# Splitting the experts' weights beside the first causal stage's heads, and loading the first value weights a stage ahead

**Profile.** The page is one execution under the profiler, slowest core; times in us unless marked ns, Lnnn a source line. Parts: engine busy times, 40 slices in busy tenths (PEclk is TensorE's granted clock), DMA queues, the critical chain, the costliest instruction groups (busy, mean ns, idle before and its releaser), DMA issues. The chain is left out here.

```text
span 2083.3 us, 31489 instructions
## 1 busy us (share of the span) xinstructions
PE 1831.8 (88%) x8522; PEld 1495.0 (72%) x8522; DVE 1373.3 (66%) x4175; ACT 1032.5 (50%) x2461; POOL 620.2 (30%) x1048
## 2 busy tenths in 40 slices
PE   7664478999899898998999987999899998999898
PEld 6553366778777786777777776777677776777787
DVE  5999984443999974443899994443699995454311
ACT  2665544552566553552567652554366753455111
POOL 0666631221344331220234430221133441122022
PEclk9887689999999999999999998999999999999899
DMA  4344523311223203210222223220133221320164
GB/s 144 133 151 151 186 92 132 102 41 49 80 89 103 93 29 132 94 59 26 84 92 89 89 64 121 72 82 11 61 105 107 89 82 51 123 81 31 63 220 155
DMA packets 87145, 195.71 MB, mean 94 GB/s; under 512 B 10352, under 2 KB 37744, under 8 KB 86960
## 3 DMA queue, kind: packets, MB, share of 16 engines
q1 hardware_dynamic: 84272, 191.47, 27.5%
q10 hardware_dynamic: 2688, 2.11, 0.3%
HBM read 165.62 MB, written 27.92 MB: 93 GB/s over the span
## 5 line engine op out<-in xcount | busy, mean ns | idle before, releaser
L547 PE MATMUL bank<-tT_hi,wgu 128*128 128x512 f32 x800 | 290.5, 423 | 19.7 <-ACT act_g L565 10.4
L1239 DVE BATCH_NORM_STATS2 bn_True<-r_True 128x6 f32<-128x512 f32 x432 | 268.9, 692 | 3.2 <-ACT r_True L1086 3.2
L854 POOL TENSOR_SCALAR r_True<-R_True,tau_True 128x256 f32<-128x256 f32 x432 | 198.0, 478 | 181.3 <-DVE tau_True L1266 181.3
L1086 ACT ACTIVATE r_True<-R_True,neg_tau_True 128x256 f32<-128x256 f32 x432 | 179.4, 498 | 90.2 <-DVE tau_True L1266 90.2
L530 POOL TENSOR_TENSOR act_g<-act_g,cwB 128x512 f32<-128x512 f32 x88 | 112.3, 1276 | 342.8 <-ACT act_g L565 342.8
L1528 POOL TENSOR_SCALAR prob_rest<-prob_rest,rinv_rest 128x128 f32<-128x128 f32 x192 | 100.2, 541 | 369.3 <-DVE rinv_rest L1723 369.3
L909 PE MATMUL bank<-fold_G,wT_True 128*128 128x256 f32 x768 | 176.1, 382 | 26.5 <-ACT R_True L1075 17.0
L547 PEld LDWEIGHTS bank<-tT_hi,wgu 128*128 128x128 f32 x800 | 153.1, 191 | 59.6 <-DVE hidden L573 13.2
L1075 ACT ACTIVATE R_True<-bank,one_less_max_True 128x256 f32<-128x256 f32 x288 | 112.1, 472 | 161.9 <-DVE one_less_max_True L1219 161.9
L557 PE MATMUL bank<-wd,hidden 128*128 128x256 f32 x800 | 190.2, 381 | 1.2 <-DVE hidden L573 1.2
L909 PEld LDWEIGHTS bank<-fold_G,wT_True 128*128 128x128 f32 x768 | 143.0, 190 | 52.5 <-ACT R_True L1075 22.2
(11 more groups left out here) (277 smaller groups left out, 3870.0 us busy)
## 6 DMA issues: line engine op xcount, KB each, us to landing
wgu<-halves SPq DMA_DIRECT2D x100, 512.0 KB, 3.4
halves<-parts SPq DMA_DIRECT2D x49, 512.0 KB, 2.9
first_w<-halves SPq DMA_DIRECT2D x32, 512.0 KB, 3.2
wd<-in_wd SPq DMA_DIRECT2D x100, 128.0 KB, 3.4
whole<-in_units SPq DMA_DIRECT2D x49, 256.0 KB, 3.4
wv_rest<-halves SPq DMA_DIRECT2D x12, 1024.0 KB, 5.8
w_odd_rest<-halves SPq DMA_DIRECT2D x24, 512.0 KB, 3.6
cwB<-cw_dram SPq DMA_DIRECT2D x32, 256.0 KB, 3.8
```

Of the source, the lines that this page charges most:

```text
L547: last = pe.matmul(self.ps[bank[which]][:, :], self.wgu[:, n % BUFS, w, which, c, :], t[:, c, :], start=(i == 0), stop=(i == len(terms) - 1))
L854: last = pool.tensor_scalar(r[:, i, j, e, :], R[:, pair[i], j, e, :], BIG, tau[:, i, 2 * j + e:2 * j + e + 1], ALU.min, ALU.max)
L1086: last = act.activation(r[:, i, j, e, :], R[:, pair[i], j, e, :], ACT.Relu, bias=neg_tau[:, pair[i], 2 * j + e:2 * j + e + 1])
L1239: dve.bn_stats(bn[:, k % 2, i, j, :], r[:, i, j, :, :].rearrange("p e n -> p n e")).then_inc(m.stats_done, 1)
```

**Starting point.**

| what | value |
| --- | --- |
| median of 3 runs | 2086.21 us (2083.38 to 2091.26) |
| the profiled execution's own time | 2085.12 us |
| span of the profiled execution | 2083.3 us |
| TensorE matmuls busy | 1831.8 us (88%) |
| VectorE busy | 1373.3 us (66%) |
| ScalarE busy | 1032.5 us (50%) |
| GpSimd busy | 620.2 us (30%) |
| units loaded for the split | 49 loads of 256 KB, 3.4 us to landing |
| their parts stored | 49 stores of 512 KB, 2.9 us to landing |
| value weights of the later causal stages | 12 loads of 1024 KB, 5.8 us to landing |

**Task.**

```python
def _L0_attn_ref(hidden, memory, ...):
    ...
    for _ in range(NUM_STEPS):                       # 3 steps, 8 heads, 256 memory rows
        scores = jnp.einsum('bhsd,hnd->bhsn', xi, K) * beta
        w = entmax15(scores)
        xi = jnp.einsum('bhsn,hnd->bhsd', w, V)
    ...
def _L0_ffn_ref(hidden_states, ...):
    h = rmsnorm(x, ln1_w)
    q, k, v = (h @ wq), (h @ wk), (h @ wv)           # 16 heads of 128
    ...
    x = x + ao                                       # causal softmax attention @ wo
    h = rmsnorm(x, ln2_w)
    ...                                              # softmax router, top 6 of 16 experts
    g = jnp.einsum('td,eid->eti', t, eg_w)
    u = jnp.einsum('td,eid->eti', t, eu_w)
    hh = jax.nn.silu(g) * u
    routed = jnp.einsum('eti,edi,te->td', hh, ed_w, cw)
    ...                                              # and a shared expert of width 352
x = x + _L0_attn_ref(_layernorm(x), ...)
x = x + _L0_ffn_ref(_layernorm(x), ...)
```

**Patch.** The split of the 25 units of experts' weights is taken out of the first memory stage, where GpSimd now splits one unit instead of two between its sweeps, and is done in the first causal stage, two units after each head's scaling, with the tiles tT, tT_hi and tT_lo as its buffers. One tile, w_parts, of three slots takes the place of the experts' weight tiles of the later stages, of the value weights' tile (slots 0 and 1) and of the odd heads' tile (slot 2). Since it is held throughout, the first group of value weights and head 1's weights of a causal stage are now issued at the end of the memory stage before it.

```diff
+    m.w_parts = tile("w_parts", [P, BUFS, 2, 2, DC, P], F32R)
...
+def load_values(sp, m, group):
+    at = V_FROM + group * DC
+    sp.dma_start(m.w_parts[:, 0:DC, :, :, :, :].rearrange("p b s w c n -> p b (s w c n)").bitcast(F32),
+                 m.halves[at:at + DC].rearrange("c p n -> p c n")).then_inc(m.wv_in, 16)
...
+def load_early(sp, m, b):
+
+    if isinstance(b, int) and b == B:
+        return
+    load_values(sp, m, 0)
+    load_head(sp, m, 1, m.w_parts[:, DC, :, :, :, :])
...
# Experts
-        self.wgu = tile(f"wgu_{self.lag}", [P, BUFS, 2, 2, DC, P], F32R)
+        self.wgu = m.w_parts
...
                 self.load_weights(sp, k + 2)
+        load_early(sp, m, b + 1)
         sp.wait_ge(m.result_ready, b * TB + TB)
...
# Split
+    def load(self, sp, n):
         m = self.m
+        if n >= 2:
+            sp.wait_ge(m.split_done, n - 1)
+        sp.dma_start(self.whole[:, n % 2, :], self.io["units"][n]).then_inc(m.whole_in[n % 2], 16)
+
+    def store(self, sp, n):
+        m = self.m
+        sp.wait_ge(m.split_done, n + 1)
+        sp.dma_start(m.halves[n], self.parts[n % 2][:, :, :].rearrange("p s n -> p (s n)").bitcast(F32)).then_inc(m.split_stored[n % 2], 16)
...
# memory_attention, sync
-                split.sync(sp)
+                for n in range(GU_FROM + 2):
+                    if n >= 2:
+                        split.store(sp, n - 2)
+                    if n < GU_FROM:
+                        split.load(sp, n)
+                split.stored(sp, GU_FROM)
+                load_first(sp, m, 0)
+                load_early(sp, m, 0)
...
# memory_attention, gpsimd
-                if not beside:
-                    for unit in range(2 * n, min(2 * n + 2, UNITS)):
-                        split.part(pool, unit)
+                if not beside and n < GU_FROM:
+                    split.part(pool, n)
...
# causal_attention
-        w_odd = tile("w_odd", [P, 2, 2, DC, HD], F32R)
-        w_head = (m.first_w, w_odd)
-        wv = tile("wv", [P, DC, 2, GROUP * HD], F32R)
+        w_head = (m.first_w, m.w_parts[:, DC, :, :, :, :])
+        wv = value_weights(m)
+        split = Split(m, io, m.tT, (m.tT_hi, m.tT_lo)) if isinstance(b, int) else None
...
+        def split_units(h):
+
+            return range(min(GU_FROM + 2 * h, UNITS), min(GU_FROM + 2 * h + 2, UNITS))
...
# causal_attention, sync
-            load_v(0)
-            load_head(sp, m, 1, w_odd)
+            if split:
+                for n in split_units(0):
+                    split.load(sp, n)
             for h in range(H - 2):
                 sp.wait_ge(m.qk_done, b * (2 * H) + 2 * (h + 1))
                 load_head(sp, m, h + 2, w_head[h % 2])
                 made = v_made(h)
                 if made % GROUP == 0 and made < H and made > v_made(h - 1):
                     sp.wait_ge(m.v_done, b * H + made)
-                    load_v(made // GROUP)
+                    load_values(sp, m, made // GROUP)
                 if h == 0:
                     sp.dma_start(wo[:, :, :], io["wo"].rearrange("(h p) d -> p h d", p=P)).then_inc(m.wo_in, 16)
+                if split and h > 0:
+                    for n in split_units(h - 1):
+                        split.store(sp, n)
+                    for n in split_units(h):
+                        split.load(sp, n)
+            if split:
+                split.stored(sp, UNITS)
...
# causal_attention, gpsimd
             for h in range(H):
                 scale(h)
+                if split:
+                    for n in split_units(h):
+                        split.part(pool, n)
```

More of the change, by code:

```diff
@@ L389, in load_head, with value_weights @@
     sp.dma_start(dst[:, :, :, :, :].rearrange("p s w c n -> p (s w c n)").bitcast(F32), m.halves[h]).then_inc(m.w_in[h % 2], 16)
+def value_weights(m):
+    return m.w_parts[:, 0:DC, :, :, :, :].rearrange("p b s w c n -> p b s (w c n)")
+def load_values(sp, m, group):
+    at = V_FROM + group * DC
+    sp.dma_start(m.w_parts[:, 0:DC, :, :, :, :].rearrange("p b s w c n -> p b (s w c n)").bitcast(F32),
+                 m.halves[at:at + DC].rearrange("c p n -> p c n")).then_inc(m.wv_in, 16)
 def load_first(sp, m, b):
@@ L585, with __init__, stored @@
 class Split:
-    def __init__(self, nc, ctx, m, io):
-        tile = lambda n, s, d=F32: ctx.enter_context(nc.sbuf_tensor(n, s, d))
+    def __init__(self, m, io, whole, parts):
         self.m, self.io = m, io
-        self.whole = tile("whole", [P, 2, PART])
-        self.parts = tile("parts", [P, 2, 2, PART], F32R)
-    def sync(self, sp):
+        self.whole, self.parts = whole, parts
+    def load(self, sp, n):
         m = self.m
[L597 to L605, removed]
+        if n >= 2:
[5 more added lines that the diff above has]
+        sp.dma_start(m.halves[n], self.parts[n % 2][:, :, :].rearrange("p s n -> p (s n)").bitcast(F32)).then_inc(m.split_stored[n % 2], 16)
+    def stored(self, sp, units):
+        for e in range(2):
+            sp.wait_ge(self.m.split_stored[e], 16 * len(range(e, units, 2)))
     def part(self, pool, n):
@@ L611, in part @@
             pool.wait_ge(m.split_stored[n % 2], 16 * (n // 2))
-        pool.tensor_copy(self.parts[:, n % 2, 0, :], self.whole[:, n % 2, :]).then_inc(m.rounded, 1)
+        pool.tensor_copy(self.parts[n % 2][:, 0, :], self.whole[:, n % 2, :]).then_inc(m.rounded, 1)
         pool.wait_ge(m.rounded, n + 1)
-        pool.tensor_tensor(self.parts[:, n % 2, 1, :], self.whole[:, n % 2, :], self.parts[:, n % 2, 0, :].bitcast(F32), ALU.subtract) \
+        pool.tensor_tensor(self.parts[n % 2][:, 1, :], self.whole[:, n % 2, :], self.parts[n % 2][:, 0, :].bitcast(F32), ALU.subtract) \
             .then_inc(m.split_done, 1)
@@ L817, in memory_attention @@
         experts = Experts(nc, ctx, m, ps, io, out, b - 1, ((6, 7), (6, 7))) if beside else None
-        split = None if beside else Split(nc, ctx, m, io)
+        split = None if beside else Split(m, io, tile("whole", [P, 2, PART]), [tile(f"parts{e}", [P, 2, PART], F32R) for e in range(2)])
         block = ctx.enter_context(nc.Block())
```

**After the run.** Change in run time: -0.78%.

The changed kernel took 2069.16 us, the median of 7 runs (2063.75 to 2075.16), against 2086.21 us before: a ratio of 0.9922, with a 95% interval of 0.9898 to 0.9946. That is 0.8% faster, 17 us, and clear of the spread. The profiled execution took 2074.38 us with a span of 2072.6 us. TensorE's matmuls were busy for 1835.6 us, VectorE for 1357.3 us (1373.3 before), ScalarE for 1031.1 us and GpSimd for 617.6 us.

A forecast was written before the change was run, and what follows sets the result against it. The prediction took VectorE to bound the first memory stage and TensorE the causal stages. Its terms were 0 + 0 + 0 on 2086.2 us; it forecast 2085 us, between 2075 and 2095.

The forecast's parts named there:

- the gain here is about 0: First memory stage: VectorE sets the pace without waiting for GpSimd, so taking about 47 us off GpSimd gains about 0.
- the way to a faster kernel: First memory stage: a quieter GpSimd would shorten VectorE's operations; chance of faster by over 0.5% 0.10.
- The early loads: Causal stages: loading the first value weights a stage ahead saves nothing; the second group's wait of 3.35 us stays.
- The split beside the heads: First causal stage: 3.8 us of added GpSimd work in each of 13 heads fits and doesn't delay the next scaling; cost 0.
- the strongest way to slower: First causal stage: late transfers put 1.9 us before the scaling in 13 heads, adding 25 us; slower by over 0.5%: 0.09.

**Why the prediction was wrong about the time, point by point.**

**The main cause.** The kernel became 17 us faster because GpSimd's split holds VectorE's small operations far less in the first memory stage. VectorE's busy time up to the first causal stage fell from 265.6 to 248.5 us, and that stage began at 300.9 instead of 318.8 us; the stretch less VectorE's busy time stayed at 52 to 53 us. Of the 17 us, 14.6 us were in operations on 128x16 and 128x8 numbers. Doubling GpSimd's split instructions in the changed kernel, with no further transfer, brought the busy time to 269.5 us, the start to 322.1 us and the kernel to 2093.5 us; leaving every second unit's GpSimd work out of the kernel before, with all its transfers kept, gave 253.9 us of busy time, a start at 306.1 us and 2071.9 us. The move of the split alone took 2069.4 us, the earlier loads alone 2083.5 us, against 2086.3 us of the kernel before in the same measurement.

**The step that failed: "the gain here is about 0".** The prediction took it that moving about 47 us of GpSimd work out of the stage saves nothing, since VectorE sets the pace there and no wait of VectorE for GpSimd was listed. Both of these are true, and the conclusion is false. An engine that is held in the midst of an instruction shows no wait: the hold is inside the instruction's duration. The prediction looked at one group, the 144 statistics operations of 687 ns, which GpSimd doesn't hold; they take 687 ns after as well. (It said that GpSimd writes most of the tiles that they read; it is half, 144 of 288.) It spoke of the right mechanism as the way to a faster kernel and said that no row showed it. The trace did show it, in the groups by form of the same stretch: a 128x8 tensor_tensor of 358 ns and a 128x16 tensor_scalar of 293 ns, beside a tensor_tensor of the same 128x16 shape at 169 ns. In the later memory stages of the same trace the same two lines have medians of 170 and 174 ns, with largest instances of 174 and 177 ns (least, median and largest ns):

```profile
L1250 DVE TENSOR_TENSOR bn_True<-bn_True,neg_tau_True x54: 158/170/174, 538.1 to 1724.6; 128x8 f32<-128x8 f32 x54
...
L1266 DVE TENSOR_SCALAR tau_True<-neg_tau_True x72: 174/174/177, 531.0 to 1728.5; 128x16 f32<-128x16 f32 x72
```

The excess is a price that could have been read: 24 x (293 - 174) ns and 18 x (358 - 170) ns make 2.9 and 3.4 us from these two groups alone.

**What is held, and what isn't.** In the kernel before, small tensor_tensor and scalar_tensor_tensor with two inputs in SBUF (the core's on-chip memory), and tensor_scalar from SBUF to SBUF, were stretched to as much as 1.2 us, ending 0.02 to 0.04 us after GpSimd's instruction. The reciprocal of z_m with its one input took 253 to 254 ns in all 12 instances, three of them beside the split, and the statistics 687 ns in the mean, though the split ran beside 82 of the 144. The Trainium skill's page "SBUF — State Buffer", section "Who interferes with whom", says that GpSimd and VectorE share one pair of ports as an exclusive lock; that a VectorE operation with two SBUF inputs contends with a GpSimd instruction that reads SBUF, as does one in a two-port mode; and that whichever issues first keeps the pair for its whole instruction while the other blocks. The traces agree: 1.23 us for an operation of 0.18 us that started 0.07 us after a subtract of 1.26 us on GpSimd. The traces show the hold; that a port is its reason is the page's statement, and in which mode the tensor_scalar ran no trace shows.

**Why halving the work took most of the hold away.** By the timelines it is a matter of when GpSimd runs. With one unit between sweeps, its 1.9 us lie mostly beside the statistics and the maxima, which aren't held (all maxima together took 32.2 us before and 32.3 us after): 83% of the split's time there, added up over the trace after, against 64% before and 58% with the split's instructions doubled. A second unit reaches into the run of small operations behind them. With the units at other moments other operations were held: the making of tau in the kernel before (293 ns), the 128x8 sum of the means with the instructions doubled (492 ns).

**The early loads: right.** The prediction held that loading the first value weights a stage ahead saves nothing, since the first value matmul never waited for them. With that half of the change alone the kernel took 2083.45 us, a ratio of 0.9995 (0.9983 to 1.0007) to the kernel before. The wait that exists, for the second group of value weights, was 3.35 us before and 3.20 us after in the second causal stage.

**The split beside the heads: right that it fits, wrong that it is free.** The prediction held that 3.8 us of split a head doesn't delay GpSimd's scaling. In the first causal stage after, GpSimd still sat waiting for the reciprocals before 13 of the 16 scalings (52.7 us in all, against 118.6 us in 16 waits before). What the prediction named as the strongest way to slower did happen in part: the units' transfers came late nine times (total, times and longest wait in us):

```profile
POOL tT_hi L634 <- DMA tT<-in_units: 21.6, 9, 5.8
```

Two scalings therefore began 1.3 and 1.5 us after their reciprocal instead of 0.2 us; TensorE shows no wait for a scaling, so neither cost the 1.9 us a head of that rival. The hold went along with the split, too: an operation of VectorE on 128x256 numbers that ran beside it took 915 ns instead of 406 ns in the mean (before, then after).

```profile
L1740 DVE TENSOR_SCALAR y<-x_all,mv_x,root_x 128x256 f32<-128x256 f32 x4 | 1.4, 406 | 0.0
```

```profile
L1778 DVE TENSOR_SCALAR y<-x_all,mv_x,root_x 128x256 f32<-128x256 f32 x4 | 3.4, 915 | 0.0
```

Here that cost nothing, because VectorE then sat idle for 3.66 us until TensorE's next matmul.

Yet something is given back. The three kernels with the split there (the changed one, the one with the split's instructions doubled and the one with the move alone) needed 478.0, 476.1 and 477.6 us from the first causal stage's start to the second's, and the three without it (the kernel before, the one with the earlier loads alone and the one with all transfers but half of GpSimd's work) 473.4, 473.4 and 474.2 us: about 3 to 4 us. Most of that is lost early: head 1's reciprocals came 27.4 us after the stage's start in all three with the split, and 24.9 to 25.1 us after it in the three without. TensorE's waits up to there are nearly the same before and after (1.52, 0.69 and 2.29 us; 1.52, 0.69 and 2.36 us), so the loss lies in the matmuls' own durations, and TensorE's granted clock fits it: it was 0.83 and 0.91 in the first and second 20 us of that stage after, 0.91 and 1.00 before. These are TensorE's lines in stretches of 4 us around the stage's start and around the wait for the second group of value weights, of the kernel before and then of the one after (from and to, length, busy us of TensorE's matmuls and their count, the granted clock, DMA share and GB/s).

```profile
314.80:318.80 4.00, 0.66 (x2) 0.61 0.00 0
318.80:322.80 4.00, 3.18 (x8) 0.53 0.66 233
322.80:326.80 4.00, 3.31 (x15) 1.00 0.78 292
334.80:338.80 4.00, 1.71 (x8) 1.00 1.04 395
338.80:342.80 4.00, 4.00 (x23) 1.00 1.10 352
```

```profile
296.90:300.90 4.00, 0.41 (x2) 0.98 0.00 0
300.90:304.90 4.00, 3.15 (x8) 0.50 0.41 133
304.90:308.90 4.00, 3.31 (x11) 0.66 0.17 37
316.90:320.90 4.00, 1.64 (x9) 1.00 0.85 322
320.90:324.90 4.00, 4.00 (x15) 0.57 1.09 354
```

TensorE is nearly idle while the stages change, and the clock falls to 0.50 to 0.53, its level of 1.2 GHz. Before, it was back at full in the stretch that begins 4 us after the stage's start; after, that stretch still shows 0.66. And behind the wait of 2.36 us for the second group of value weights the clock fell once more, to 0.57, while behind the like wait of 2.29 us in the kernel before it stayed at full; a value matmul at 321.58 us took 0.63 us where its like before took 0.40 us. Later in the stage the changed kernel also waits 0.52 us for another group of value weights. Why the clock differs stays open; the kernel with the split's instructions doubled and the one with the move alone both show 0.84 in the stage's first 20 us, the one with the earlier loads alone and the one with half of GpSimd's work left out 0.90.

**What to carry to other kernels.**

Read the spread of an engine's durations, not only its waits: an operation whose mean is well above its median, or above its like in another stage, may be held by something, and the neighbour on another engine that ends just before it does points to the holder. Where VectorE sets the pace with chains of small SBUF operations, as in this stage, GpSimd's work beside them isn't free even though no one waits for it; put it beside operations that aren't held (here the statistics and the reciprocals), or into a stage where VectorE has time. To price it, take for each small group its count times its mean less its median, or less its like in another stage; where most instances are held the median is no measure (169, 485 and 869 ns were the least, median and largest of the 128x8 sum with the split's instructions doubled).

**What was not expected of the hardware.**

A 128x16 operation of 0.17 to 0.18 us took up to 1.2 us beside one GpSimd instruction, seven times its own length, so that some of the smallest instructions, on 128x16 and 128x8 numbers, carried 14.6 of the 17 us. What the hold costs depends on when GpSimd works, not only on how long: the second half of the split's instructions cost 21 us (the stage's end at 322 instead of 301 us, with 24 units split twice over or once); in the kernel before, about the same number of instructions at other moments ended the stage at 319 us. And fifty transfers more or less in the stage, at a DMA share of 0.42 or 0.24, did nothing that can be seen: with all 49 loads and stores kept and half of GpSimd's work left out, the stretch less VectorE's busy time was 52.1 us, with the change 52.5 us.
